# Third weight's magnitudes and signs in the up stage, and pair 0 of the second norm on ScalarE

### What does this kernel compute?

```python
def _quantize(w):
    gamma = jnp.mean(jnp.abs(w))
    return jnp.clip(jnp.round(w / (gamma + EPS)), -1.0, 1.0)

def _bitlinear(x, w):
    return jnp.matmul(x, _quantize(w).T)
...
    x1 = _bitlinear(x, w1)
    x2 = _bitlinear(x, w2)
    hidden = jax.nn.sigmoid(x1) * x2
    return _bitlinear(hidden, w3)
...
h = _layernorm(x, axis=-1) * (1 + ca) + sa
x = x + ga * _L0_attn_ref(h, ...)
h = _layernorm(x, axis=-1) * (1 + cb) + sb
x = x + gb * _L0_ffn_ref(h, w1, w2, w3)
```

### What does the change do?

ScalarE takes the magnitudes and signs of the third weight between the sigmoids of the up stage rather than ahead of the second norm's first modulation, and puts off some high parts. It normalises pair 0 of the second norm, which VectorE did. On VectorE, threshold and quantisation of the third weight come behind product 8 and low part 5; before, they stood around products 6 to 8. On TensorE the sum over the partitions moves behind the ninth unit, and a wait for `hm` in front of it goes.

```diff
--- before.py
+++ after.py
@@ -199,7 +199,7 @@
         down_done, ffn_scaled, out_ready = sem("down_done"), sem("ffn_scaled"), sem("out_ready")
 
         ORDER = [(h, j) for h in range(NH) for j in range(HC)]
-        ACT_NORMS = [(0, 1), (1, 1), (1, 2)]
+        ACT_NORMS = [(0, 1), (1, 0), (1, 1), (1, 2)]
 
         def cols(h):
             return slice(h * N, (h + 1) * N)
@@ -369,9 +369,8 @@
             abs_sums(1)
             signs(1)
             spread_rows(2, gb_rows, 1)
-            abs_sums(2)
-            signs(2)
-
+
+            norm_apply(1, 0)
             act.wait_ge(mod_b_ready, 3)
             modulate(1, 0)
             norm_apply(1, 1)
@@ -405,13 +404,19 @@
             sigmoid(4)
             hid_hi_part(1)
             sigmoid(5)
-            for n in range(2, 6):
-                hid_hi_part(n)
+            abs_sums(2)
+            hid_hi_part(2)
+            hid_hi_part(3)
             for n in range(6, len(ORDER)):
                 sigmoid(n)
-                if n >= 7:
-                    hid_hi_part(n - 1)
-            hid_hi_part(len(ORDER) - 1)
+                if n == 6:
+                    signs(2)
+                if n in (7, 8):
+                    hid_hi_part(n - 3)
+                if n >= 9:
+                    hid_hi_part(n - 3)
+            for n in range(9, len(ORDER)):
+                hid_hi_part(n)
 
 
         @block.vector
@@ -693,7 +698,6 @@
             norm_stats(1, 0)
             quantise(0, both, slice(4 * P, HID))
             add_y(1)
-            norm_apply(1, 0)
             norm_stats(1, 1)
             threshold(1)
             quantise(1, both, slice(0, REST + 2 * P))
@@ -738,19 +742,19 @@
             product(5)
             for n in range(1, 4):
                 hid_lo_part(n)
+            product(6)
+            product(7)
+            hid_lo_part(4)
+            product(8)
+            hid_lo_part(5)
             threshold(2)
             quantise(2, slice(0, 3), slice(0, D))
-            product(6)
-            hid_lo_part(4)
-            product(7)
-            hid_lo_part(5)
-            product(8)
+            product(9)
             quantise(2, slice(3, HC), slice(0, D))
-            product(9)
+            product(10)
             hid_lo_part(6)
-            product(10)
+            product(11)
             hid_lo_part(7)
-            product(11)
             for n in range(8, len(ORDER)):
                 hid_lo_part(n)
 
@@ -1061,14 +1065,13 @@
             for n in (4, 5):
                 up(n, slice(0, N)).then_inc(up_done, 1)
 
-            pe.wait_ge(hm_ready, KC * (PAIRS + 3))
-            gamma(2)
             pe.wait_ge(hm_lo_ready, PAIRS + 3)
             for n in (HC, HC + 1, HC + 2):
                 up(n, first_pair)
             pe.wait_ge(hm_lo_ready, 2 * PAIRS)
             for n in (HC, HC + 1, HC + 2):
                 up(n, second_pair).then_inc(up_done, 1)
+            gamma(2)
             for n in range(HC + 3, len(ORDER)):
                 up(n, slice(0, N)).then_inc(up_done, 1)
```

### What did one profiled run look like?

The page is one execution under the profiler, slowest core; times in us unless marked ns, Lnnn a source line. Parts: engine busy times, 40 slices in busy tenths (PEclk is TensorE's granted clock), DMA queues, the critical chain, the costliest instruction groups (busy, mean ns, idle before and its releaser), DMA issues.

```text
span 82.5 us, 1415 instructions
## 1 busy us (share of the span) xinstructions
PE 76.8 (93%) x468; PEld 66.4 (81%) x468; DVE 68.9 (83%) x183; ACT 54.6 (66%) x107; POOL 14.3 (17%) x23
## 2 busy tenths in 40 slices
PE   2999999989999999999999989999999999999940
PEld 2749786577888888988988879988999889999930
DVE  2035999789999889999999999966999999999960
ACT  0613775949999979999999468899956769300000
POOL 4003120528708631000303031200000000000000
PEclk9999999999999999999999999999999999999999
DMA  0899999999900000000000000000000000003351
GB/s 15 140 334 379 431 411 411 420 409 401 404 33 8 0 4 0 0 0 0 8 0 0 0 0 0 0 0 0 8 0 0 0 4 0 0 0 125 135 193 64
DMA packets 3323, 8.95 MB, mean 108 GB/s; under 512 B 370, under 2 KB 754, under 8 KB 3316
## 3 DMA queue, kind: packets, MB, share of 16 engines
q1 hardware_dynamic: 3168, 8.78, 28.4%
q10 hardware_dynamic: 148, 0.07, 0.4%
HBM read 7.81 MB, written 1.05 MB: 107 GB/s over the span
## 4 chain that ended last, share of the span: by engine, by line
PE 53%; DVE 20%; ACT 9%; issue 7%; DMA 6%; POOL 1%; ACTq 0%
PE bank L1038 24%; PE bank L1090 7%; PE bank L843 6%; PE bank L1094 6%; DMA x<-x_in 6%; PE bank L837 4%; PE bank L823 4%; ACT hm L277 3%; DVE w12q L557 3%; ACT kv_in L328 3%; DVE stats L425 3%; ACT sq_junk L332 2%; DVE xn L454 2%; DVE qc L649 2%; DVE x L689 2%
## 5 line engine op out<-in xcount | busy, mean ns | idle before, releaser
L1038 PE MATMUL bank<-hm_hi,w12q 128*128 128x256 f32 (+1 forms) x68 | 16.3, 321 | 0.3 <-ACT hm L277 0.3
L1038 PE MATMUL bank<-hm_lo,w12q 128*128 128x256 f32 (+1 forms) x68 | 15.7, 312 | 0.0
L1038 PEld LDWEIGHTS bank<-hm_hi,w12q 128*128 128x128 f32 x68 | 10.8, 188 | 1.6 <-DVE hm_lo L472 0.5
L777 POOL TENSOR_TENSOR rstd<-var_eps,minus_half 128x2 f32<-128x2 f32 x8 | 6.3, 794 | 31.6 <-DVE var_eps L435 31.6
L1038 PEld LDWEIGHTS bank<-hm_lo,w12q 128*128 128x128 f32 x68 | 11.0, 188 | 0.9
L1090 PE MATMUL bank<-w3q,hid_hi 128*128 128x256 f32 x48 | 10.7, 283 | 0.0
L277 ACT ACTIVATE hm<-bank,mod,scale 128x256 f32<-128x256 f32 x16 | 8.1, 560 | 3.7 <-PE bank L837 3.6
L1094 PE MATMUL bank<-w3q,hid_lo 128*128 128x256 f32 x40 | 9.9, 283 | 0.0
L425 DVE BATCH_NORM_STATS2 stats<-x 128x6 f32<-128x256 f32 x16 | 6.0, 416 | 4.3 <-DMA x<-x_in 4.1
L394 ACT ACTIVATE sig<-bank 128x512 f32<-128x512 f32 (+1 forms) x12 | 7.1, 593 | 3.6 <-PE bank L1038 3.5
L718 DVE TENSOR_TENSOR hid<-bank,sig 128x512 f32<-128x512 f32 (+1 forms) x12 | 8.3, 689 | 1.4 <-ACT sig L394 1.1
(11 more groups left out here) (103 smaller groups left out, 157.8 us busy)
## 6 DMA issues: line engine op xcount, KB each, us to landing
w<-w_in SPq DMA_DIRECT2D x2, 704.0 KB, 9.4
wm<-wm_in SPq DMA_DIRECT2D x3, 256.0 KB, 5.2
wm<-wm_in SPq DMA_DIRECT2D x1, 768.0 KB, 12.0
w<-w_in SPq DMA_DIRECT2D x1, 768.0 KB, 15.0
out<-x SPq DMA_DIRECT2D x3, 256.0 KB, 2.1
x<-x_in SPq DMA_DIRECT2D x2, 256.0 KB, 5.5
w_kv<-w_kv_in SPq DMA_DIRECT2D x1, 512.0 KB, 6.0
x<-x_in SPq DMA_DIRECT2D x1, 512.0 KB, 7.0
```

Of the source, the lines that this page charges most:

```text
L1038: last = nc.tensor.matmul(up_bank[n % 3][m][:, cs], w12q[:, k, c0[m]:c0[m] + P], t[:, k, h * N + cs.start:h * N + cs.stop], start=(i == 0 ...
```

### What were the times without the change?

| | before |
|---|---|
| median of 3 runs | 84.6 us (84.42 to 84.72) |
| profiled execution, its own time | 84.41 us |
| its span in the profile | 82.5 us |
| TensorE matmul busy | 76.8 us (93%) |
| VectorE busy | 68.9 us (83%) |
| ScalarE busy | 54.6 us (66%) |
| GpSimd busy | 14.3 us (17%) |

### What did the forecast say?

The prediction took TensorE to bound the kernel from the up projections to the last down projection. Attention stage 0 to +0.1 us, up stage +1.5 us; summed as 84.6 + 1.5 = 86.1 us, range 85.3 to 86.8 us.

### Faster or slower?

The kernel now needs 2.5% more time.

The changed kernel takes 86.67 us (86.5 to 86.89, five runs), beside 84.49 us (84.42 to 84.72) for the kernel before in the same comparison: a ratio of 1.0249, with a 95% interval of 1.0233 to 1.0265. It is slower by 2.2 us. (Units, products and parts are counted from 0, so product 7 belongs to the eighth sigmoid.)

A forecast was written before the change was run, and what follows sets the result against it.

The forecast's parts named there:

- The main cause, the signs of the third weight in the up stage: Up stage: signs behind the seventh sigmoid hold ScalarE, delay the third weight's quantisation and the down projection: +1.5 us.
- Nothing to win in the attention stage: Attention stage: TensorE was already contiguous there, so moving ScalarE's passes away wins little; this part counted 0 to +0.1 us.
- The magnitudes fit into ScalarE's pause: Up stage: magnitudes fit roughly into ScalarE's 1.37 us pause ahead of the seventh sigmoid, as two high parts are put off.
- Pair 0's normalisation on ScalarE: Attention stage: ScalarE's normalisation is the longer way, so TensorE's transpose of pair 0 may come some 0.1 us later.
- The last up products keep their times: End of the up stage on TensorE: times unchanged, as products 7 and 8 still come just ahead of them.
- strongest way to the other side: VectorE's freed 0.73 us and ScalarE running ahead finish quantisation by the last up product: about 84.4 us; faster given 0.05.

### Why was the prediction right, and the steps it missed?

The forecast was slower, 86.1 us with a range of 85.3 to 86.8 us; the measured time is 86.67 us, beside 84.49 us before. The main cause is the pass that takes the third weight's signs: between two sigmoids of the up stage it delays that weight's quantisation, for which the down projection waits, and left out of the changed kernel it gave back 1.02 us. (Units and products are counted from 0, so product 5 belongs to the sixth sigmoid. The profile of the changed kernel is 0.24 us late already at VectorE's first addition of y in the second norm, ahead of all that was changed; "offset" below means such a delay.)

**The main cause, the signs of the third weight in the up stage: right.** The pass takes 1.48 us and stands on ScalarE between the seventh and the eighth sigmoid. VectorE's product behind the eighth sigmoid stood idle for 1.17 us, and all that follows it in VectorE's list, the quantisation of the third weight too, came later; the down projection needs that whole weight and stood for 1.0 us. With the signs pass left out of the changed kernel the time was 85.65 for 86.67 us, and TensorE's wait for the weight was gone. The chain from the start of the seventh sigmoid to the end of the quantisation was forecast as 7.8 us (62.34 to 70.1 us) and took 7.87 us (62.85 to 70.72 us). Its price, forecast as 1.5 us together with VectorE's later order, is borne out too: with pair 0's normalisation put back on VectorE and all else of the change kept, the kernel took 86.11 us, 1.53 us over the kernel before. That it fits so closely is partly luck. In that run's profile the seventh sigmoid starts 0.21 us earlier than before (62.27 us less an offset of 0.14 us, beside 62.34 us), as the sum over the partitions, 0.52 us, no longer stands ahead of its product and TensorE's new wait there is only 0.28 us, and the chain is 0.1 us longer than forecast; the forecast had neither.

**Nothing to win in the attention stage: right.** There ScalarE's passes over the third weight were beside TensorE's work, not ahead of it. With pair 0's normalisation back on VectorE and the passes still moved away, ScalarE stood for 3.05 us there, and the first up product came at the time of before, once that profile's offset of 0.14 us is taken off.

**The magnitudes fit into ScalarE's pause: right.** They took from 59.52 us to 61.27 us (four instructions of ScalarE in the profile of the changed kernel, the last one from 61.08 us for 0.19 us), the two high parts behind them were done by 62.32 us, and the seventh sigmoid still waited 0.53 us for TensorE.

**Pair 0's normalisation on ScalarE, mis-sized.** The forecast allowed 0 to 0.1 us for it, and the runs show 0.5 us: putting it back on VectorE gave 86.11 for 86.67 us, and in the trace of the changed kernel the first up product came 0.51 us late beyond the offset (46.43 for 45.68 us, less 0.24 us). The forecast named the two lengths and did not carry them through. ScalarE began when VectorE would have (41.84 us less the offset of 0.24 us, beside 41.62 us), but needed 1.67 us, to 43.51 us, for the two scale operations and the two tiles, where VectorE needs 0.73 us. That is 0.92 us later for the pair, and TensorE had 0.51 us of y products to do meanwhile (VectorE's normalisation ended at 42.35 us, the transpose began at 42.86 us); the remaining 0.4 us and a little for its restart came out as the delay of all that follows. The signs' chain starts at a sigmoid that waits for up products, so this delay stands ahead of it and adds to it: with the signs left out and the normalisation put back together, the time was 85.27 us, lower than with either alone.

**The last up products keep their times: wrong.** The sum over the partitions had stood just ahead of units 6 to 8 and took 0.52 us from its start to the next product (57.87 to 58.39 us). Product 5, whose bank the ninth unit needs, ended at 59.93 us, and that unit began at 60.32 us; without the 0.52 us ahead of it TensorE would have been there at 59.80 us. With the sum moved behind these units TensorE waits for product 5 (0.28 us beyond the usual step, to its start at 60.73 us), and pays the sum later all the same, from 64.47 to 64.98 us. Moving the sum and VectorE's order alone in the kernel before cost 0.5 us, 85.09 for 84.58 us. This wait and one more long first step (0.58 us behind the sum in the changed kernel, where the later steps of its kind take 0.47 us) make about 0.4 us, inside that run's interval (1.0035 to 1.0081, 0.3 to 0.7 us). In the changed kernel this delay does not come on top of the signs' chain, as TensorE waits for the third weight behind it anyway; it is why leaving out the signs gave back 1.02 us and not 1.5 us.

**The sum.** The forecast's 1.5 us, measured as 1.53 us, and the normalisation's 0.56 us make 2.1 us, beside 2.2 us measured. So the term that the forecast had too small is the normalisation. Counted the other way, from what is left without it and without the signs: 0.69 us over the kernel before, of which the order of VectorE and of TensorE alone made 0.5 us. The remaining 0.2 us, in which the magnitudes and the put-off high parts lie, is not shown to be theirs: the intervals of the two runs overlap, and the offsets of their profiles differ by 0.16 us (38.69 and 38.53 us at VectorE's first addition of y).

The forecast's strongest way to the other side, that VectorE's freed 0.73 us brings the up stage forward, failed at its first step: VectorE used the freed time to wait for the modulated pair.

### What carries over to other kernels?

A pass that fills an engine's idle time costs nothing where it stands; before moving it, look up which of the later steps stands behind it in the new place, and follow that one through every list to where the busiest engine waits. Idle time of an engine is room only up to the next step that others wait for: the pause of 1.37 us ahead of the seventh sigmoid, widened by putting off two high parts, took the magnitudes' 1.75 us, but the signs of 1.48 us went behind that sigmoid, where the pause had ended, and held the eighth. And a small step that the busiest engine does may be hiding a wait: the sum over the partitions took 0.5 us and gave VectorE the time for product 5, so moving it brought the wait and kept the cost.

### What did the runs show of the hardware?

GpSimd's inverse deviation of a pair, always 128x2 numbers, is not of one length in these traces. The timeline of GpSimd in the kernel after, the three pairs of the second norm up to 52 us:

```profile
40.69 1.06 POOL L781 TENSOR_TENSOR rstd<-var_eps,minus_half 128x2 f32<-128x2 f32 x1 [9.15 <-DVE var_eps L440]
43.12 0.69 POOL L781 TENSOR_TENSOR rstd<-var_eps,minus_half 128x2 f32<-128x2 f32 x1 [1.37 <-DVE var_eps L440]
48.93 0.73 POOL L781 TENSOR_TENSOR rstd<-var_eps,minus_half 128x2 f32<-128x2 f32 x1 [5.12 <-DVE var_eps L440]
```

The first takes 1.06 us and the others 0.69 and 0.73 us. Only the first began while a quantisation of VectorE with two tiles as inputs was running (40.59 to 41.20 us). In the kernel before the same operation took 1.00 us, beside a quantisation from 40.29 to 40.91 us. The Trainium skill, SBUF — State Buffer, section "SBUF: two separate sides", says that a VectorE operation with two SBUF inputs and a GpSimd operation that reads SBUF lock each other out of a shared pair of ports, whichever starts second waiting. GpSimd's lengths agree with that; VectorE's do not show the other half of it: its quantisation of 128x640 numbers at 43.20 us began while GpSimd's second operation (43.12 to 43.81 us) ran and took 0.89 us, in line with 0.61 us for 128x384 and 0.74 us for 128x512 in the same trace, so no wait is seen in it. No run took the quantisation away, so it is not shown to be the reason.

Putting Abs and Sign between sigmoids brought no gap on ScalarE: Sign starts at 63.34 us, before the recorded end of the sigmoid at 62.85 + 0.60 us, and the next sigmoid at 64.72 us as the signs end. The Trainium skill, ScalarE: Activation LUTs, section "Table sets: the hidden batching unit", says that cheap functions, Abs among them, are in every table set, so that they need no switch of tables. For Abs the trace agrees, 59.52 us directly behind a sigmoid that ran from 59.04 us for 0.58 us; Sign shows no gap either.

TensorE's first step behind a wait is longer than the later ones in these traces: 0.23 us for the first down product of the kernel after (70.77 to 71.00 us), and 0.12 us from each to the next behind it. In the kernel before, where it followed the up products without a wait, the first step took 0.12 us too (68.61 to 68.73 us).
